# Reordering the queues of SP, ScalarE, VectorE and GpSimd in the attention stage of a fused cross-attention and ffn kernel

## Chip, cores and metric

One core of a Trainium2 chip. The metric is the time of one execution on the device, in microseconds (us). The engines are called PE (TensorE), DVE (VectorE), ACT (ScalarE), POOL (GpSimd) and SP (SyncE, which here only issues DMAs).

## What is computed

One transformer layer in float32 on x of shape (128, 128, 256), with a context of the same shape. The attention is by correlation: for each batch and each channel, K and Q are correlated over the 128 positions through a Fourier transform, the four largest values and their lags are taken, and V is rolled inside each head by lag modulo 16 and mixed with the softmax of the four values.

```python
def xattn(queries, keys, values, wq, wk, wv, wo):      # 16 heads of 16 channels
    Q = (queries @ wq).reshape(Bv, Lv, H, Dh).transpose(0, 2, 3, 1)
    ...                                                # K, V the same way
    corr = jnp.fft.irfft(jnp.fft.rfft(Q, axis=-1) * jnp.conj(jnp.fft.rfft(K, axis=-1)), n=Lv, axis=-1)
    top_vals, top_idx = jax.lax.top_k(corr, k_top)     # k_top = 4
    w = jax.nn.softmax(top_vals, axis=-1)
    for i in range(k_top):
        gather_idx = (t[None, None, :] - top_idx[..., i]) % Dh
        rolled = jnp.take_along_axis(V, gather_idx[..., None], axis=2)
        out = out + w[..., i, None] * rolled
    return out.transpose(0, 2, 1, 3).reshape(Bv, Lv, D_MODEL) @ wo

x = x + xattn(layernorm(x), ctx, ctx, wq, wk, wv, wo)
x = x + ffn(layernorm(x), W_in, b_in, W_out, b_out)    # exact gelu, 1024 hidden, 8 and 16 bit quantization
```

## The kernel before

The kernel has three stages. The first, attention, goes over 64 pairs of batches (PAIRS). The second is the first matmul of the ffn with its gelu (L640), over 32 quads, and the third is the second matmul (L671). The diff touches the first alone.

All of the attention stage is unrolled. Each engine has its own queue, run in order, and each queue is written as a sequence of steps `step(t)` followed by a drain written out by hand. In a step an engine works on several pairs at once, each in another phase: `take_k(t - 1)` is the work take_k on pair t-1. Semaphores, one for each kind of work, count how many pairs are through. `wait(eng, S["xt_ready"], p)` holds the engine's queue until p pairs are through, and so holds everything written behind it. The order inside a step is thus a choice by hand, and the same waits hold whatever the order is.

The way of a pair p through the stage:

- SP loads the turned context into `cturn` (load_turned), the turned x into `xturn` (load_x_turned) and x (load_x). `cturn` and `xturn` are single buffers: load_turned(p) waits until mix_ct has read pair p-1 (`ct_mixed` >= p), load_x_turned(p) until low_xt has read pair p-1 (`xt_ready` >= p). x has eight buffers.
- POOL forms sums and differences of the context halves (mix_ct), ACT rounds them to 16 bit (high_ct), POOL takes the rest (low_ct). high_xt and low_xt do the same for x.
- PE projects: project_k, project_v, project_q (L478, L523, L491). ACT copies the results out (take_k, take_v, take_q_half), and the DVE forms both halves of q with the layernorm's scale (mix_q).
- PE transforms (transform, L509), ACT copies (take_q), the DVE multiplies (products), POOL adds (add_terms), PE transforms back (inverse, L564).
- The DVE finds the four largest values and their places (top_values, top_places, head_lags), makes a one-hot table of the lags (one_hot), and POOL and ACT make the exponentials (take_shift, exponent). The DVE weighs and sums (sum_ex, weigh_hot, invert_sum, sum_hot, mask_sum, spread_weights) and turns the result (turn_weights, which gives `bt_done`).
- SP spreads it over the blocks of the matrix `mt` with four small DMAs (spread_blocks). The last five pairs are spread by ACT.
- PE applies it to V (attend, L535), ACT and POOL split the result (high_ot, take_ot, low_ot), PE projects it (project_out, L548), the DVE adds x (residual), SP stores that (store_x1).
- Then comes the second layernorm. POOL forms minus the mean (minus_mean2), ACT the squares, POOL both layernorms' scales (scale_both, for the second one of pair p and the first one of pair p+6), ACT normalizes (normalize2), the DVE takes the largest magnitude (magnitude). statistics1 and moments1 on the DVE belong to the first layernorm.

In steps 10 to 32 the DVE also works on the ffn weights (weights(t)), in steps 22 to 45 ACT does, and in steps 4 to 12 SP loads them, with one transposing DMA at step 38.

PE's step is the same before and after: project_k(t), project_v(t), project_q(t), project_out(t-4), attend(t-3), transform(t), inverse(t-1).

POOL's step is low_ct(t-1), mix_ct(t), low_xt(t-1), low_ot(t-5), minus_mean2(t-6), take_shift(t-3), scale_both(t-7), add_terms(t-2).

Of the kernel before, what the change touches and what calls it, by code (L numbers as in the profile page):

```python
# [32 lines left out]
W_STEP = 10  # L33
AHEAD = 6
# [58 lines left out]
def xattn_ffn_kernel(nc, x, x_turned, ctx_turned, wq, wk, wv, wo, w_in, b_in, w_out, b_out, table, inv_table, out, x1_dram, h_dram):  # L93
# [8 lines left out]
    PAIRS = B // 2  # L102
# [8 lines left out]
    with ExitStack() as ctx:  # L111
# [197 lines left out]
        def _(sp):  # L309
# [38 lines left out]
            def step(t):  # L348
                if active(t, 4):
                    spread_blocks(t - 4)  # L350
                load_turned(t + 1)
                if t > 0:
                    load_x_turned(t)
                if active(t, 6):
                    store_x1(t - 6)
                load_x(t + 1)
                if t == 1:
                    sp.dma_start(inv32[:, :, :], inv_table).then_inc(S["direct_in"], 16)
                c = 2 * (t - W_LOAD)
                if 0 <= c < FC:  # L360
                    sp.dma_start(w_in_raw[:, c:c + 2], w_in.rearrange("(c p) d -> p c d", p=P)[:, c:c + 2]).then_inc(S["w_in_loaded"], 16)
                if FC <= c < 2 * FC:
                    sp.dma_start(w_out_raw[:, c - FC:c - FC + 2], w_out.rearrange("(c p) n -> p c n", p=P)[:, c - FC:c - FC + 2]).then_inc(S["w_out_in"], 16)
                if t == W_LOAD + FC:
                    sp.dma_start(b_in_sb[:, :], b_in.rearrange("(c p) -> p c", p=P), allow_slow_non_contiguous=True).then_inc(S["b_in_in"], 16)
                    sp.dma_start(b_out_sb[:, :], b_out.rearrange("(a n) -> a n", a=1).broadcast_to([P, D])).then_inc(S["b_out_in"], 16)
                if t == W_STEP + 28:
                    sp.wait_ge(S["w_in_staged"], FC // 2)
                    sp.dma_start_transpose(win16.rearrange("p f c n -> p (f c) n"), w_in_q.rearrange("p c d -> p (c d)")).then_inc(s_win, 16)

            for t in range(PAIRS - 1):
                step(t)
            load_x_turned(PAIRS - 1)
            store_x1(PAIRS - 7)
# [314 lines left out]
        def _(act):  # L689
# [130 lines left out]
            def step(t):  # L820
                if active(t, 6):
                    squares(t - 6)
                if active(t, 1):
                    take_k(t - 1)
                if active(t, 3):
                    exponent(t - 3)
                if active(t, 1):
                    take_v(t - 1)
                if active(t, 0):
                    high_ct(t)  # L830
                    if t == 0:
                        high_w(1)
                if active(t, 1):
                    take_q_half(t - 1)
                if active(t, 7):
                    normalize2(t - 7)
                if active(t, 0):
                    high_xt(t)
                if active(t, 4):
                    high_ot(t - 4)  # L840
                    take_ot(t - 4)
# [10 lines left out]
            for t in range(PAIRS - 1):  # L852
                step(t)
            squares(PAIRS - 7)
            take_k(PAIRS - 2)
            exponent(PAIRS - 4)
            take_v(PAIRS - 2)
            high_ct(PAIRS - 1)
            take_q_half(PAIRS - 2)
# [4 lines left out]
            normalize2(PAIRS - 8)  # L864
            take_q_half(PAIRS - 1)
            squares(PAIRS - 6)
# [4 lines left out]
            take_q(PAIRS - 1)  # L871
            spread_blocks(PAIRS - 4)
# [96 lines left out]
        def _(pool):  # L969
# [74 lines left out]
            def step(t):  # L1044
# [8 lines left out]
                if active(t, 6):  # L1053
                    minus_mean2(t - 6)
                if active(t, 3):
                    take_shift(t - 3)
                scale_both(t - 7)
# [9 lines left out]
            scale_both(PAIRS - 8)  # L1067
            low_ot(PAIRS - 6)
            take_shift(PAIRS - 4)
# [54 lines left out]
        def _(dve):  # L1124
# [229 lines left out]
            def step(t):  # L1354
                if active(t, 3):
                    top_values(t - 3)
                if active(t, 2):
                    products(t - 2)
                if active(t, 3):
                    top_places(t - 3)  # L1360
                    head_lags(t - 3)
                    one_hot(t - 3)
                    sum_ex(t - 3)
                    weigh_hot(t - 3)
                    invert_sum(t - 3)
                    sum_hot(t - 3)
                    mask_sum(t - 3)
                if active(t, 1):
                    mix_q(t - 1)
                if active(t, 3):  # L1370
                    spread_weights(t - 3)
                    turn_weights(t - 3)
                if active(t, 0):
                    statistics1(t)
                    moments1(t)
                if active(t, 5):
                    residual(t - 5)
                if active(t, 7):
                    magnitude(t - 7)
# [9 lines left out]
            for t in range(PAIRS - 1):  # L1389
                step(t)  # L1390
            top_values(PAIRS - 4)
            products(PAIRS - 3)
            top_places(PAIRS - 4)
            statistics1(PAIRS - 1)
            moments1(PAIRS - 1)
            head_lags(PAIRS - 4)
            one_hot(PAIRS - 4)
            sum_ex(PAIRS - 4)
            weigh_hot(PAIRS - 4)
            invert_sum(PAIRS - 4)  # L1400
            sum_hot(PAIRS - 4)
            mask_sum(PAIRS - 4)
            mix_q(PAIRS - 2)
            spread_weights(PAIRS - 4)
            turn_weights(PAIRS - 4)
            residual(PAIRS - 6)
            products(PAIRS - 2)
            top_values(PAIRS - 3)
            mix_q(PAIRS - 1)
            magnitude(PAIRS - 8)  # L1410
            top_places(PAIRS - 3)
            head_lags(PAIRS - 3)
            one_hot(PAIRS - 3)
            sum_ex(PAIRS - 3)
            weigh_hot(PAIRS - 3)
            invert_sum(PAIRS - 3)
# [213 lines left out]
```

## Time and profile before

| | us |
|---|---|
| median of 3 runs (1052.38 to 1053.79) | 1052.56 |
| the profiled execution, its own time | 1052.56 |
| its span, first to last instruction | 1050.7 |
| attention stage, to the first matmul of L640 | 581.80 |
| from there to the end of the span | 468.9 |

| busy in the whole span | us | share |
|---|---|---|
| PE | 1020.9 | 97% |
| DVE | 985.4 | 94% |
| ACT | 885.6 | 84% |
| POOL | 516.1 | 49% |

The span is one execution on the chip. An engine's busy time is the union of its instructions. Matmuls overlap, and their ends are modelled, so PE's busy time hides short gaps; the starts of its blocks show them. POOL has almost nothing to do after the attention stage, and its share is an average over both.

### The profile page before, as it was taken

How to read it: one execution, taken by the hardware profiler on the slowest of the kernel's cores; microseconds unless marked ns; L12 is line 12 of the kernel's file. 1: busy time of each engine (PE TensorE's matmuls, PEld its weight loads, DVE VectorE, ACT ScalarE, POOL GpSimd, SP SyncE). 2: the span in 40 equal slices, each digit the busy share in tenths (PEclk: the TensorE clock that was granted, in tenths of full speed). 3: DMA queues.
4: the chain of work that ended last, by engine and by line, in shares of the span. 5: the costliest groups of instructions: out<-in, count | busy, mean ns of one | idle time of the engine just before them, and what ended most of it. 6: DMA issues, size and time to landing. Idle time of an engine off the chain costs nothing. (4 is left out here: it accounts for less than half of the span.)

```text
span 1050.7 us, 30275 instructions
## 1 busy us (share of the span) xinstructions
PE 1020.9 (97%) x9870; PEld 763.5 (73%) x9870; DVE 985.4 (94%) x2838; ACT 885.6 (84%) x1569; POOL 516.1 (49%) x742
## 2 busy tenths in 40 slices
PE   6899999999999999999988999999999999999998
PEld 5788888888888888888866444444444888888887
DVE  4899999999999999999978999999997999999998
ACT  4578787888888888888867788888888999999996
POOL 6799888998999999999965300000001000000000
PEclk9999999999999999999998999999999999999999
DMA  5345444343345444444421598999989999999995
GB/s 174 117 159 164 147 127 138 120 148 125 130 144 150 131 131 129 137 150 142 129 75 52 172 326 305 318 305 298 296 305 365 346 359 350 362 349 358 351 354 198
DMA packets 145111, 226.82 MB, mean 216 GB/s; under 512 B 76256, under 2 KB 87520, under 8 KB 140896
## 3 DMA queue, kind: packets, MB, share of 16 engines
q1 hardware_dynamic: 143600, 224.00, 62.7%
q8 instruction: 65, 1.06, 0.4%
q10 hardware_dynamic: 1392, 1.31, 0.4%
q14 instruction: 54, 0.44, 0.1%
HBM read 121.26 MB, written 83.89 MB: 195 GB/s over the span
## 5 line engine op out<-in xcount | busy, mean ns | idle before, releaser
L671 PE MATMUL sums<-wout,arena 128*128 128x256 f16 x2048 | 229.7, 273 | 1.2 <-DVE arena L1552 1.2
L671 PEld LDWEIGHTS sums<-wout,arena 128*128 128x128 f16 x2048 | 197.0, 98 | 32.4 <-DVE arena L1545 7.3
L1552 DVE SCALAR_TENSOR_TENSOR arena<-arena,wout_rel 128x512 f16<-128x512 int16 x256 | 180.3, 745 | 2.0 <-ACT arena L942 0.9
L640 PE MATMUL sums<-arena,win 128*128 128x512 f16 x512 | 115.9, 379 | 0.7 <-DVE arena L1497 0.7
L640 PE MATMUL bank<-arena,win 128*128 128x512 f16 x512 | 115.7, 379 | 0.0
L1516 DVE TENSOR_REDUCE hmax_all<-arena 128x1 f32<-128x1024 f32 x96 | 111.3, 1211 | 2.9 <-ACT arena L899 2.9
L1113 POOL CAST store_x<-one 128x1 bf16<-128x1 f32 x1 | 0.2, 193 | 218.8 <-DVE one L1534 218.8
L942 ACT ACTIVATE arena<-arena,wout_rel 128x512 f16<-128x512 int16 x159 | 106.2, 706 | 0.0
L899 ACT ACTIVATE arena<-sums,b_in_sb,z_scale 128x512 f32<-128x512 f32 x128 | 97.5, 778 | 9.7 <-PE sums L640 5.1
L935 ACT ACTIVATE arena<-arena,one 128x1536 int16<-128x1536 f32 x63 | 99.2, 1575 | 4.5 <-DVE arena L1552 3.0
L491 PE MATMUL sums<-store_x,arena 128*128 128x256 f16 x768 | 94.2, 272 | 2.8 <-ACT arena L691 2.8
L478 PE MATMUL sums<-store_x,arena 128*128 128x256 f16 x768 | 96.1, 275 | 0.0
L548 PE MATMUL sums<-store_x,arena 128*128 128x256 f16 x762 | 94.6, 274 | 0.4 <-POOL arena L1027 0.4
L640 PEld LDWEIGHTS sums<-arena,win 128*128 128x128 f16 x512 | 50.0, 98 | 61.6 <-issue 1.2
L523 PE MATMUL bank<-arena,store_x 128*128 128x256 f16 x768 | 94.3, 273 | 0.3 <-DVE store_x L1157 0.3
L640 PEld LDWEIGHTS bank<-arena,win 128*128 128x128 f16 x512 | 50.1, 98 | 60.4
L766 ACT ACTIVATE store_x<-arena 128x256 f32<-128x256 f32 x118 | 59.0, 500 | 41.3 <-POOL arena L982 41.3
L691 ACT ACTIVATE arena<-bank 128x512 f16<-128x512 f32 (+1 forms) x130 | 77.5, 597 | 17.8 <-PE bank L535 15.0
L491 PEld LDWEIGHTS sums<-store_x,arena 128*128 128x128 f16 x768 | 72.1, 98 | 17.4 <-issue 7.4
L564 PEld LDWEIGHTS bank<-inv,arena 64*128 64x128 f32 x1024 | 63.4, 190 | 26.4 <-issue 26.4
L1015 POOL TENSOR_TENSOR arena<-arena 128x512 f32<-128x512 f32 x64 | 81.2, 1269 | 2.3 <-DVE arena L1270 2.0
L478 PEld LDWEIGHTS sums<-store_x,arena 128*128 128x128 f16 x768 | 70.6, 98 | 16.2 <-issue 1.0
(152 smaller groups left out, 2376.3 us busy)
## 6 DMA issues: line engine op xcount, KB each, us to landing
hidden_scratch<-arena SPq DMA_DIRECT2D x32, 1536.0 KB, 5.5
arena<-hidden_scratch SPq DMA_DIRECT2D x64, 768.0 KB, 6.7
arena<-in_ctx_turned SPq DMA_DIRECT2D x64, 256.0 KB, 2.9
arena<-in_x_turned SPq DMA_DIRECT2D x64, 256.0 KB, 3.2
arena<-in_x SPq DMA_DIRECT2D x64, 256.0 KB, 3.6
x_scratch<-arena SPq DMA_DIRECT2D x64, 256.0 KB, 3.4
arena<-x_scratch SPq DMA_DIRECT2D x32, 512.0 KB, 5.8
out<-arena SPq DMA_DIRECT2D x31, 512.0 KB, 4.3
```

Source lines behind the costliest of these rows:

```text
L478: last = nc.tensor.matmul(bank[1][:, b * D:(b + 1) * D], ct16[:, i, c, b * P:(b + 1) * P], w16[:, j, 3, c, :], start=c == 0 and k == 0, st ...
L491: last = nc.tensor.matmul(bank[1][:, b * D:(b + 1) * D], xt16[:, i, c, b * P:(b + 1) * P], w16[:, j, 0, c, :], start=c == 0 and k == 0, st ...
L523: last = nc.tensor.matmul(bank[7][:, e * D:(e + 1) * D], w16[:, j, 1, c, e * P:(e + 1) * P], ct16[:, i, c, :].rearrange("p (s b j) -> p b ...
L548: last = nc.tensor.matmul(pair(7)[:, 1, :] if p == PAIRS - 1 and b == 1 else pair(0)[:, b, :], ot16[p % 2][:, i, c, b, :], w16[:, j, 2, c, :],
L640: last = nc.tensor.matmul(bank[f][:, :].rearrange("p (n t) -> p n t", n=4), win16[:, f, c, :], xt[q % 3][:, s, :, c, :], start=s == 0 and ...
L671: last = nc.tensor.matmul(bank[m * 2 + k // 2][:, k % 2 * D:(k % 2 + 1) * D], gbuf[:, s, f, k * P:(k + 1) * P], wout16[:, f, :], start=f = ...
L899: nc.scalar.activation(dst, bank[b][:, :], ACT.Gelu, bias=b_in_sb[:, f:f + 1], scale=z_scale[:, f:f + 1]).then_inc(S[done], 1)
L935: nc.scalar.activation(hq[:, a:b, :].rearrange("p f t -> p (f t)"), src, ACT.Copy, scale=h_up).then_inc(S["c_hq"], 1)
L942: nc.scalar.activation(gbuf[:, 0, f, :], hq[:, f, :], ACT.Copy, scale=wout_rel[:, f:f + 1]).then_inc(S["c_hi_act"], 1)
L1015: nc.gpsimd.tensor_tensor(csum, prod[:, :, 0, :], prod[:, :, 1, :], ALU.add).then_inc(S["sums_done"], 1)
L1516: V.tensor_reduce(hmax[:, bass.ds(q, 1), k], halls[m][:, 2 * k:2 * k + 2, :], AX_XY, ALU.max, apply_absolute_value=True).then_inc(S["b_max ...
L1552: V.scalar_tensor_tensor(gbuf[:, 1, f, :], hq[:, f, :], wout_rel[:, f:f + 1], gbuf[:, 0, f, :], ALU.mult, ALU.subtract).then_inc(S["c_lo"], 1)
```

## The change

The orders inside the steps are changed on SP, ACT, POOL and the DVE, together with the drains that belong to them. Each piece of work and each wait stays as it is; some work is done one step later than before: on the DVE the weighing and turning of a pair (t-4 instead of t-3) and moments1 (t-1 instead of t), on SP the spreading (t-5 instead of t-4), the storing (t-7 instead of t-6). The loads of SP are written for pair t instead of t+1.

```diff
@@ SP @@
             def step(t):
-                if active(t, 4):
-                    spread_blocks(t - 4)
-                load_turned(t + 1)
-                if t > 0:
+                if active(t, 7):
+                    store_x1(t - 7)
+                if active(t, 0) and t >= X_FIRST:
+                    load_x(t)
+                if active(t, 5):
+                    spread_blocks(t - 5)
+                if active(t, 0) and t > 0:
+                    load_turned(t)
+                if active(t, 0) and t > 0:
                     load_x_turned(t)
-                if active(t, 6):
-                    store_x1(t - 6)
-                load_x(t + 1)
+                if 0 < t < X_FIRST:
+                    load_x(t)
...
             for t in range(PAIRS - 1):
                 step(t)
+            store_x1(PAIRS - 8)
+            load_x(PAIRS - 1)
+            spread_blocks(PAIRS - 6)
+            load_turned(PAIRS - 1)
+            store_x1(PAIRS - 7)
             load_x_turned(PAIRS - 1)
-            store_x1(PAIRS - 7)
@@ ACT @@
             def step(t):
-                if active(t, 6):
-                    squares(t - 6)
                 if active(t, 1):
                     take_k(t - 1)
-                if active(t, 3):
-                    exponent(t - 3)
-                if active(t, 1):
                     take_v(t - 1)
+                if active(t, 7):
+                    normalize2(t - 7)
                 if active(t, 0):
                     high_ct(t)
...
+                if active(t, 3):
+                    exponent(t - 3)
                 if active(t, 1):
                     take_q_half(t - 1)
-                if active(t, 7):
-                    normalize2(t - 7)
+                if active(t, 6):
+                    squares(t - 6)
                 if active(t, 0):
                     high_xt(t)
@@ POOL @@
+                scale_both(t - 7)
                 if active(t, 3):
                     take_shift(t - 3)
-                scale_both(t - 7)
@@ DVE @@
             def step(t):
+                if active(t, 4):
+                    weigh_hot(t - 4)
+                if active(t, 4):
+                    invert_sum(t - 4)
+                    sum_hot(t - 4)
+                    mask_sum(t - 4)
+                if active(t, 1):
+                    moments1(t - 1)
+                if active(t, 4):
+                    spread_weights(t - 4)
                 if active(t, 3):
                     top_values(t - 3)
+                if active(t, 4):
+                    turn_weights(t - 4)
                 if active(t, 2):
                     products(t - 2)
                 if active(t, 3):
                     top_places(t - 3)
                     head_lags(t - 3)
-                    one_hot(t - 3)
-                    sum_ex(t - 3)
-                    weigh_hot(t - 3)
-                    invert_sum(t - 3)
-                    sum_hot(t - 3)
-                    mask_sum(t - 3)
                 if active(t, 1):
                     mix_q(t - 1)
-                if active(t, 3):
-                    spread_weights(t - 3)
-                    turn_weights(t - 3)
                 if active(t, 0):
                     statistics1(t)
-                    moments1(t)
+                if active(t, 3):
+                    one_hot(t - 3)
+                if active(t, 7):
+                    magnitude(t - 7)
                 if active(t, 5):
                     residual(t - 5)
-                if active(t, 7):
-                    magnitude(t - 7)
+                if active(t, 3):
+                    sum_ex(t - 3)
```

The new constant X_FIRST is 3. In the drains of ACT, POOL and the DVE the same pieces stand in another order. PE's queue is not changed.

## Rows read from the trace of the kernel before

**Rows 1.** Busy time by stretch: the window, its length, then each engine's busy us.

```profile
300.00:400.00 100.00, 100.00 (x1250) 83.78 (x1246) 97.92 (x407) 86.82 (x204) 93.17 (x133) 1.00 0.46 141
```

**Rows 2.** Timeline of PE, one settled step (start us, us, what).

```profile
309.10 1.48 PE L478 MATMUL sums<-store_x,arena 128*128 128x256 f16 x12
310.42 1.47 PE L523 MATMUL bank<-arena,store_x 128*128 128x256 f16 x12
...
314.35 1.06 PE L535 MATMUL bank<-arena,store_x 128*128 128x128 f32 x8
...
317.46 1.48 PE L478 MATMUL sums<-store_x,arena 128*128 128x256 f16 x12
```

**Rows 3.** Timeline of PE, project_k of two steps in the stretch of the DVE's weights.

```profile
231.87 1.48 PE L478 MATMUL sums<-store_x,arena 128*128 128x256 f16 x12
...
240.51 1.48 PE L478 MATMUL sums<-store_x,arena 128*128 128x256 f16 x12
```

**Rows 4.** Timeline of SP's DMA issues: start us, how long SP was at it, count.

```profile
31.68 3.84 SPq L337 DMA_DIRECT2D arena<-arena  x4
35.56 0.58 SPq L324 DMA_DIRECT2D arena<-in_ctx_turned  x1
...
310.79 0.43 SPq L328 DMA_DIRECT2D arena<-in_x_turned  x1
311.26 0.43 SPq L341 DMA_DIRECT2D x_scratch<-arena  x1
311.74 0.43 SPq L320 DMA_DIRECT2D arena<-in_x  x1
...
516.10 2.42 SPq L337 DMA_DIRECT2D arena<-arena  x4
...
524.45 3.13 SPq L337 DMA_DIRECT2D arena<-arena  x4
527.63 0.58 SPq L324 DMA_DIRECT2D arena<-in_ctx_turned  x1
```

**Rows 5.** The view of the DMAs: KB each, median us from issue to landing.

```profile
arena<-in_ctx_turned SPq DMA_DIRECT2D x64, 256.0 KB, 2.9
...
arena<-arena SPq DMA_DIRECT2D x236, 16.0 KB, 1.8
```

**Rows 6.** Timeline of POOL: the first half of mix_ct, and low_xt.

```profile
306.11 0.73 POOL L1022 TENSOR_TENSOR arena<-arena 128x256 f32<-128x256 f32 x1 [0.17 <-POOL arena L1031]
...
307.49 1.16 POOL L1035 TENSOR_TENSOR arena<-arena 128x512 f16<-128x512 f32 x1
```

**Rows 7.** Timeline of ACT: take_v, high_ct, take_q_half, normalize2.

```profile
311.93 0.60 ACT L736 ACTIVATE store_x<-bank 128x512 f32<-128x512 f32 x1 [0.27 <-PE bank L523]
312.43 0.62 ACT L691 ACTIVATE arena<-arena 128x512 f16<-128x512 f32 x1
313.25 0.47 ACT L730 ACTIVATE arena<-sums,arena 128x256 f32<-128x256 f32 x1 [0.19 <-PE sums L491]
313.62 1.08 ACT L772 ACTIVATE store_x<-arena 128x256 f32<-128x256 f32 x2
```

**Rows 8.** Timeline of the DVE: products, head_lags, mix_q, spread_weights, turn_weights.

```profile
310.03 0.67 DVE L1269 TENSOR_TENSOR arena<-arena,sums 128x512 f32<-128x512 f32 x1
...
312.40 0.18 DVE L1349 TENSOR_SCALAR sums<-arena 128x16 int32<-128x16 int32 x1
...
314.04 0.87 DVE L1260 SCALAR_TENSOR_TENSOR arena<-sums,arena 128x256 f32<-128x256 f32 x2
314.82 0.28 DVE L1246 TENSOR_TENSOR arena<-arena,sums 128x128 f32<-128x128 f32 x1
315.13 0.31 DVE L1253 STREAM_TRANSPOSE arena<-arena 128x128 f32<-128x128 f32 x1
```

**Rows 9.** The granted clock of a stretch of the fill (before the DMA share), and a stall of PE in it.

```profile
30.00:35.00 5.00, 3.69 (x54) 2.71 (x55) 3.52 (x15) 1.37 (x3) 2.96 (x4) 0.78 0.04 10
...
31.31 0.42 PE L509 MATMUL sums<-arena,cst 64*32 64x256 f32 x4 [1.95 <-DVE arena L1260]
```

More of the change, by code:

```diff
@@ L33 @@
 W_STEP = 10
+X_FIRST = 3
 AHEAD = 6
@@ L853, in _ @@
                 step(t)
-            squares(PAIRS - 7)
[L855 to L859, printed above, removed]
+            take_k(PAIRS - 2)
+            normalize2(PAIRS - 8)
+            exponent(PAIRS - 4)
+            high_ct(PAIRS - 1)
+            take_v(PAIRS - 2)
+            take_q_half(PAIRS - 2)
+            squares(PAIRS - 7)
             high_xt(PAIRS - 1)
@@ L863, in _ @@
             spread_blocks(PAIRS - 5)
-            normalize2(PAIRS - 8)
             take_q_half(PAIRS - 1)
-            squares(PAIRS - 6)
             exponent(PAIRS - 3)
@@ L871, in _ @@
             take_q(PAIRS - 1)
+            squares(PAIRS - 6)
             spread_blocks(PAIRS - 4)
@@ L1067, in _ @@
             scale_both(PAIRS - 8)
+            take_shift(PAIRS - 4)
             low_ot(PAIRS - 6)
-            take_shift(PAIRS - 4)
             add_terms(PAIRS - 3)
@@ L1354, in step @@
             def step(t):
+                if active(t, 4):
[8 more added lines that the diff above has]
+                    spread_weights(t - 4)
                 if active(t, 3):
                     top_values(t - 3)
+                if active(t, 4):
+                    turn_weights(t - 4)
                 if active(t, 2):
@@ L1390, in _ @@
                 step(t)
+            weigh_hot(PAIRS - 5)
+            invert_sum(PAIRS - 5)
+            sum_hot(PAIRS - 5)
+            mask_sum(PAIRS - 5)
+            moments1(PAIRS - 2)
+            spread_weights(PAIRS - 5)
             top_values(PAIRS - 4)
@@ L1393, in _ @@
             top_places(PAIRS - 4)
+            mix_q(PAIRS - 2)
+            magnitude(PAIRS - 8)
+            sum_ex(PAIRS - 4)
+            head_lags(PAIRS - 4)
             statistics1(PAIRS - 1)
+            one_hot(PAIRS - 4)
+            turn_weights(PAIRS - 5)
             moments1(PAIRS - 1)
-            head_lags(PAIRS - 4)
-            one_hot(PAIRS - 4)
-            sum_ex(PAIRS - 4)
+            residual(PAIRS - 6)
+            invert_sum(PAIRS - 4)
             weigh_hot(PAIRS - 4)
-            invert_sum(PAIRS - 4)
             sum_hot(PAIRS - 4)
[L1402 to L1407, printed above, removed]
             top_values(PAIRS - 3)
             mix_q(PAIRS - 1)
-            magnitude(PAIRS - 8)
+            products(PAIRS - 2)
             top_places(PAIRS - 3)
+            mask_sum(PAIRS - 4)
+            sum_ex(PAIRS - 3)
             head_lags(PAIRS - 3)
+            spread_weights(PAIRS - 4)
             one_hot(PAIRS - 3)
-            sum_ex(PAIRS - 3)
+            invert_sum(PAIRS - 3)
             weigh_hot(PAIRS - 3)
-            invert_sum(PAIRS - 3)
+            turn_weights(PAIRS - 4)
             sum_hot(PAIRS - 3)
```

## Prediction

> **What bounds the kernel now.** I read four things in turn: the busy times by stretch, PE's order of time inside one step, the DMA queue of SP, and the chain that ended last. From 100 to 540 us, the attention stage, four engines are nearly full at once: PE 100, DVE 98, POOL 93, ACT 87 of 100 us [rows 1]. A busy PE need not be a bound PE, so look at the starts. In a settled step project_k starts at 309.10 and again at 317.46, 8.36 us later, and each block starts as soon as the one before it has issued (project_v 1.32 us behind project_k), with no idle time noted [rows 2]. So there a step is PE's own work, 8.36 us. Between 101 and 292 us the step is longer, 8.64 us [rows 3]: in those steps the DVE also reduces a block of the ffn weights, and PE waits for mix_q. After 582 us the chain runs through PE alone (L640, L671), in code that the diff leaves alone. So only attention can move, and the prediction is the new length of a step.
>
> The SP queue looks idle for about half of a step, and that is what misleads. Every DMA of a step is issued there, in order, and each holds SP for some time: 0.47 us from load_x_turned to store_x1, 0.48 us on to load_x, and far more for the four small DMAs of spread_blocks [rows 4]. Over the 59 times that they are issued here, first of them to the load_turned behind, I count 2.46 to 3.88 us, mean 2.88 (first, last and a short one in [rows 4]).
>
> **The change, part by part.** No instruction is added or removed in a step; the orders of SP, ACT, DVE and POOL change, PE's doesn't.
>
> *DVE.* Weighing, masking and turning the weights of a pair go to the next step. Four instructions no longer stand right behind the one that they wait for (one_hot, weigh_hot, turn_weights, moments1). What that is worth: an instruction without such a wait starts 0.09 us before the one ahead ends (mix_q at 314.04 lasts 0.87, the next starts 0.78 later), turn_weights starts 0.03 us after it [rows 8], so 0.11 to 0.12 us each, 0.45 us in a step. DVE then needs at most 8.36 - 0.45 = 7.91 us, and with the weights' reduction (8.64 - 8.36 = 0.28 us more) 8.19, under PE's 8.36. Alone this would give the 7 us of the long steps back (24 steps by 0.28). The Trainium skill, VectorE: DVE Perf Modes, "The DRAIN you can't avoid", says that a semaphore between chained operations costs nothing extra; by it this part gives 0, and the faster rival below would come out at the time of before. The two starts just quoted speak against it, where a wait leaves the next instruction 0.12 us later.
>
> *ACT.* normalize2 (1.08 us), high_ct (0.62) and exponent now stand between take_v and take_q_half. project_v starts at 310.42, take_v at 311.93; before, take_q_half started at 313.25 [rows 2, 7]. New: 311.93 + 0.50 + 0.99 + 0.52 + 0.10 = 314.04, so it is 0.8 us later. mix_q took its q_half from 313.72 and started at 314.04, so 0.3 us of that is cover, and the end of mix_q had about 0.2 us more before PE felt it: 0.3 us of stall per step, if nothing worse holds PE. That is the price of this part by itself: 8.67 us a step.
>
> *SP, the part that decides.* load_x_turned(t) waits for xt_ready >= t, which low_xt(t-1) gives. On POOL low_xt(t-1) stands right behind mix_ct(t), and mix_ct(t) waits for load_turned(t). Before, SP issued load_turned(t+1) and then load_x_turned(t), a pair earlier, so this never closed. Now load_turned(t) and load_x_turned(t) stand together, and behind them, in order, store_x1(t-6), load_x(t+1), the four DMAs of spread_blocks(t-4), then load_turned(t+1). SP stands at load_x_turned(t) until the load in front of it has landed and POOL is through two operations; all else is queued behind. It is a loop of one step:
> - load_turned issued to landed, 2.9 [rows 5], and to POOL 0.04
> - mix_ct to the start of low_xt, 1.38, and low_xt 1.16 [rows 6], back to SP 0.04
> - load_x_turned 0.47, store_x1 0.48, load_x 0.47 [rows 4]
> - spread_blocks to the next load_turned, mean 2.88 [rows 4]
>
> Sum 9.82 us; 0.08 for issues that are slow now and then: 9.9 us a step against PE's 8.36. PE idles about 1.5 us in each, ahead of attend, and DVE's gain is hidden under that.
>
> Bounds of the loop: spreads always at 2.46 give 9.4; landings of 3.3 (contention) and spreads of 3.3 (issued behind three 256 KB transfers instead of into a quiet queue, which no row shows) give 10.6. I take the mean, as the transfers ahead have 4 us to land before load_turned is issued.
>
> The Trainium skill, DMA: Bandwidth & Descriptors, "Anatomy of one DMA", counts about 2.0 us fixed per DMA plus the bytes at 436 GB/s. For 16 KB that is 2.04 us, and the trace's median of 1.8 [rows 5] agrees roughly; summed by it alone, with nothing for the issuing queue, the loop would be some 5.2 us and no bound. The trace's spacing of issues speaks against leaving the queue out.
>
> *POOL.* scale_both ahead of take_shift: 1.6 us moved, no new wait; POOL has 0.6 us of slack a step, and in the new step more. 0.
>
> *Fill and drain.* load_turned of pairs 2 to 5 stands behind a wait and loads that it did not have; pair 5's, at 35.56 before [rows 4], I put at 38.5: +3. Once the loop holds, PE follows load_turned about 1 us closer: -1. The drain's order changes on three engines; its work doesn't: 0, within 5 either way.
>
> *Sum.* load_turned(5) to load_turned(63) took 527.63 - 35.56 = 492.1 us in 58 steps [rows 4]. New: 58 x 9.9 = 574.2, less two steps without store_x1 (0.9), plus the ten DMAs for weights, biases and the transposing load that now stand inside the loop, at 0.47 each (4.7) = 578.0. That is +85.9; with +3 and -1, +88. The profiled execution took 1052.56 us (span 1050.7), which is also the median of the runs: 1140.6, say **1141 us**.
>
> **Rivals.**
> - *A two-step chain through attend holds before the SP loop does.* project_v, the ACT chain above (4.14 us to the start of mix_q), DVE from mix_q to the end of turn_weights (7.91 - 2.70 + 0.31 = 5.52, where 2.70 is turn_weights, products, top_places and head_lags [rows 8]), four DMAs landing (2.88 - 0.6 + 1.8 = 4.1, and 0.2), and PE from attend back to project_v (8.36 - 3.93 = 4.43): 18.4 for two steps, 9.2 each. For: it is there whatever SP does. Against: 9.9 is longer. It gives 58 x 9.2 - 492 + 7 = +49, **1101**.
> - *Issues cost SP little when it runs behind, and DMAs land sooner.* If both chains shrink under 8.67, the ACT order is left: 58 x 8.67 - 492 = +11, **1063**. Against: every spacing in [rows 4].
> - *The gate.* PE idle 1.5 us in each step might lower its clock. Three stalls of 1.6 to 1.95 us in the fill (the longest in [rows 9]) brought it to a mean of 0.78 over 5 us. In the SP loop PE has 1.5 us of room, which covers that; twice as much would push a step to 10.5 and more: **1176 and up**.
> - *Faster.* DVE's 0.45 us takes the long steps to PE's 8.36, and neither SP nor ACT holds anything: 58 x 8.36 - 492 = -7, **1045**. The point from which it decides is a loop under 8.48 us, the mean step of now; for it SP's eight issues would have to take 2.9 us instead of 4.3. No row comes near.
> - *No change*: the new order is hidden in full; the same condition, narrower still.
>
> **How the numbers follow.** SP loop as sized 0.80; attend chain 0.08; clock or slower landings 0.05; ACT order only 0.03; faster 0.03; none 0.01. Predicted is the first. The range takes its bounds, 9.4 and 10.6 us (1112 to 1181), and the attend chain, with the fill's and drain's 5: 1097 to 1186. Within 0.2% (2 us) is what this kernel's runs can't tell from no change: faster 0.03, same 0.01, slower 0.96.
>
> **What would show it.** The steps of project_k 9.4 to 10.6 us apart from about 50 us on, the same in the stretch of the long steps as after it. PE idle ahead of attend (L535), up to 1.5 us, with SP's last spread DMA landing just before it. On SP load_x_turned issued some 5.5 us behind load_turned, not 0.6. POOL idle ahead of mix_ct (L1022), released by the DMA of in_ctx_turned. DVE's busy share down, and ahead of mix_q a wait. If POOL never waits for that DMA and PE waits only at transform (L509), the SP step failed and the ACT one is left; if the step is 8.36, both did. The stages after 582 us should move as a block.

## The result, and the profile after

The changed kernel took 1127.15 us (median of four runs, 1124.18 to 1129.44) against 1052.78 for the one before (median of four, one more than the three ahead of the prediction): a ratio of 1.0703, with a 95% interval of 1.0677 to 1.073. It is slower by 7%, 74 us. The forecast was 1141, in a range of 1097 to 1186.

The span grew from 1050.7 to 1123.3 us, by 72.6. The first matmul of the ffn (L649 now, L640 before) starts at 654.36, where it was 581.80: 72.6 later. What comes after lasts 468.9 us in both. So the whole loss is in the attention stage.

First SP's queue, a settled step and the start of the next (start us, how long SP was at it, line, count):

```profile
312.59 0.58 SPq L325 DMA_DIRECT2D arena<-in_ctx_turned  x1
318.08 0.33 SPq L329 DMA_DIRECT2D arena<-in_x_turned  x1
318.46 0.76 SPq L342 DMA_DIRECT2D x_scratch<-arena  x1
319.26 0.43 SPq L321 DMA_DIRECT2D arena<-in_x  x1
319.79 2.41 SPq L338 DMA_DIRECT2D arena<-arena  x4
322.24 0.58 SPq L325 DMA_DIRECT2D arena<-in_ctx_turned  x1
```

L325 is load_turned, L329 load_x_turned, L342 store_x1, L321 load_x, L338 spread_blocks. From load_turned at 312.59 SP issues nothing until load_x_turned at 318.08, 5.49 us later; everything behind it follows without a pause, and the next load_turned goes out at 322.24. In [rows 4] load_x_turned, store_x1 and load_x stood 0.47 and 0.48 us apart with nothing to wait for. What load_x_turned waits for is on POOL:

```profile
315.52 0.73 POOL L1031 TENSOR_TENSOR arena<-arena 128x256 f32<-128x256 f32 x1 [1.57 <-DMA arena<-in_ctx_turned]
316.21 0.73 POOL L1032 TENSOR_TENSOR arena<-arena 128x256 f32<-128x256 f32 x1
316.89 1.16 POOL L1044 TENSOR_TENSOR arena<-arena 128x512 f16<-128x512 f32 x1
```

mix_ct (L1031, L1032) stands idle until the load has landed, 2.93 us after its issue; low_xt (L1044) follows and ends at 318.05, 0.03 ahead of SP's next issue. That closes the loop. In [rows 6] mix_ct waited 0.17 us for POOL's own work. PE in the same step:

```profile
307.31 1.49 PE L487 MATMUL sums<-store_x,arena 128*128 128x256 f16 x12
308.63 1.47 PE L532 MATMUL bank<-arena,store_x 128*128 128x256 f16 x12
...
311.25 1.47 PE L557 MATMUL sums<-store_x,arena 128*128 128x256 f16 x12
313.78 1.16 PE L544 MATMUL bank<-arena,store_x 128*128 128x128 f32 x8 [1.06 <-DMA arena<-arena]
```

The four projections follow each other as in [rows 2]; attend (L544) then waits for the last spread DMA of its pair. The waits of the whole stretch from 100 to 500 us (us in total, times, longest us) and the busy times of its last 200 us (columns as in [rows 1]: the window, its length, busy us of PE, of PE's weight loads, DVE, ACT and POOL, the granted clock, the DMA share, GB/s) say the same:

```profile
DVE arena L1269 <- ACT arena L739: 60.6, 41, 2.0
POOL arena L1031 <- DMA arena<-in_ctx_turned: 55.9, 41, 3.8
PEld bank L544 <- DMA arena<-arena: 53.3, 40, 3.3
ACT arena L700 <- PE sums L487: 51.3, 41, 2.1
```

```profile
300.00:400.00 100.00, 87.98 (x1017) 71.00 (x1016) 78.51 (x337) 71.55 (x169) 76.89 (x109) 0.95 0.41 118
400.00:500.00 100.00, 91.62 (x1093) 75.20 (x1090) 82.69 (x356) 72.64 (x172) 81.60 (x117) 1.00 0.41 122
```

The waits come once in each of the 41 steps or nearly so, and no engine is full any more: PE 88 and 92 of 100 us, DVE 79 and 83, ACT 72 and 73, POOL 77 and 82, against 100, 98, 87 and 93 in [rows 1]. By number of microseconds the DVE's wait ahead of mix_q (L1269) leads the list, and it is not the cause: it is released by ACT (take_q_half, L739), which stands behind take_k (L700), which waits for project_k. Only the chain says which wait closes a loop. The chain that ended last, one step of it without its shortest pieces (start us, us, what):

```profile
585.49 2.88 DMA arena<-in_ctx_turned
...
588.45 0.73 POOL arena L1031
...
589.83 1.16 POOL arena L1044
...
591.00 0.33 SPq L329
...
591.38 0.43 SPq L342
...
591.86 0.43 SPq L321
...
592.38 0.51 SPq L338
...
592.94 0.60 SPq L338
...
593.58 0.59 SPq L338
...
594.21 0.59 SPq L338
...
594.85 2.88 DMA arena<-in_ctx_turned
```

There is the whole loop, 9.36 us, and no PE, DVE or ACT in it: the transfer of the turned context, mix_ct and low_xt on POOL, then seven issues of SP, 0.33 to 0.60 us each, and the transfer of the next pair.

How the 72.6 us come together, by starts in the two traces:

| | before | after | more |
|---|---|---|---|
| load_turned(5) issued | 35.56 | 39.16 | 3.6 |
| from it to load_turned(63), 58 steps | 492.1 | 565.2 | 73.2 |
| from there to project_k(62) | 7.15 | 4.84 | -2.3 |
| from there to the ffn's first matmul | 47.0 | 45.1 | -1.9 |

The mean step of project_k(4) to (62) was 8.48 us and is 9.73. It is 9.66 in the stretch where the DVE also works on the ffn weights (pairs 11 to 33) and 9.65 after it (pairs 34 to 60); before it was 8.67 and 8.36.

### The profile page after: what moved, and what is told of

Its sections match the earlier page's. It is cut to its first block, busy times and chain, and to the rows that moved or that the text cites. A ratio compares the mean times of both kernels' runs of the same rounds, so it can differ in the third digit from the quotient of the medians.

```text
span 1123.3 us, 30275 instructions
## 1 busy us (share of the span) xinstructions
PE 1036.5 (92%) x9870; PEld 766.1 (68%) x9870; DVE 970.3 (86%) x2838; ACT 880.5 (78%) x1569; POOL 515.6 (46%) x742
## 3 DMA queue, kind: packets, MB, share of 16 engines
q8 instruction: 65, 1.06, 0.4%
## 4 chain that ended last, share of the span: by engine, by line
PE 43%; SPq 9%; DMA 7%; POOL 5%; issue 2%; DVE 1%; ACT 1%; DVEq 0%; POOLq 0%; ACTq 0%
PE sums L680 20%; PE sums L649 10%; PE bank L649 10%; DMA arena<-in_ctx_turned 7%; SPq L338 5%; POOL arena L1044 3%; POOL arena L1031 2%; SPq L342 1%; SPq L321 1%; PE sums L686 1%; SPq L329 1%; POOL arena L1032 1%; PE bank L573 0%; DMA arena<-arena 0%; PE bank L544 0%
## 5 line engine op out<-in xcount | busy, mean ns | idle before, releaser
L1269 DVE SCALAR_TENSOR_TENSOR arena<-sums,arena 128x256 f32<-128x256 f32 x128 | 56.0, 479 | 95.8 <-ACT arena L739 95.8
L544 PE MATMUL bank<-arena,store_x 128*128 128x128 f32 x512 | 73.8, 287 | 64.0 <-DMA arena<-arena 60.2
L544 PEld LDWEIGHTS bank<-arena,store_x 128*128 128x128 f32 x512 | 62.0, 191 | 80.8 <-DMA arena<-arena 76.5
L649 PE MATMUL sums<-arena,win 128*128 128x512 f16 x512 | 115.9, 379 | 0.7 <-DVE arena L1519 0.7
L649 PE MATMUL bank<-arena,win 128*128 128x512 f16 x512 | 115.7, 379 | 0.0
L700 ACT ACTIVATE arena<-sums 128x512 f32<-128x512 f32 x66 | 39.3, 598 | 85.0 <-PE sums L487 82.9
L700 ACT ACTIVATE arena<-bank 128x512 f16<-128x512 f32 (+1 forms) x130 | 77.3, 596 | 35.3 <-PE bank L544 33.0
L649 PEld LDWEIGHTS sums<-arena,win 128*128 128x128 f16 x512 | 49.9, 98 | 61.6 <-issue 1.2
L649 PEld LDWEIGHTS bank<-arena,win 128*128 128x128 f16 x512 | 50.1, 98 | 60.4
L1031 POOL TENSOR_TENSOR arena<-arena 128x256 f32<-128x256 f32 x64 | 47.2, 737 | 91.7 <-DMA arena<-in_ctx_turned 91.7
```

The lines of the kernel that those rows point to most:

```text
L544: last = nc.tensor.matmul(bank[7][:, :].rearrange("p (c h b i k) -> p c h b i k", c=2, h=2, b=2, i=4)[:, c, :, b], vt[:, p, c, 1 - b, :], ...
L649: last = nc.tensor.matmul(bank[f][:, :].rearrange("p (n t) -> p n t", n=4), win16[:, f, c, :], xt[q % 3][:, s, :, c, :], start=s == 0 and ...
L700: nc.scalar.activation(dst, src, ACT.Copy).then_inc(S[done], 1)
```

## The experiments

Each kernel was timed beside the kernel before on the same chip, and the ratio is to that. Steps are the mean spacing of project_k's starts: in the stretch of the DVE's weights (pairs 11 to 33), after it (34 to 60), and over pairs 4 to 62. Times are medians. The same function has another line number in each kernel; where one matters the text names the function. "Step" in an edit means `step(t)` of the engine named; all else is as in the kernel the edit starts from.

| | starts from | us | ratio (interval) | steps |
|---|---|---|---|---|
| sp_only | before | 1123.43 | 1.0664 (1.0641 to 1.0687) | 9.58, 9.66, 9.67 |
| sp_undone | after | 1109.66 | 1.0537 (1.0511 to 1.0563) | 9.63, 9.50, 9.49 |
| pool_swap | after | 1093.95 | 1.0388 (1.0364 to 1.0412) | 9.20, 9.16, 9.14 |
| spread8 | after | 1285.83 | 1.2204 (1.217 to 1.2238) | 12.42, 12.49, 12.41 |
| dve_only | before | 1113.95 | 1.0597 (1.0567 to 1.0628) | 9.70, 9.50, 9.57 |
| act_only | before | 1101.52 | 1.0449 (1.0422 to 1.0476) | 9.35, 9.29, 9.28 |
| pool_only | before | 1052.73 | 0.9994 (0.9979 to 1.0009) | 8.61, 8.36, 8.46 |
| dve_same_step | before | 1053.44 | 0.9987 (0.9971 to 1.0003) | 8.58, 8.45, 8.48 |
| act_exponent_kept | act_only | 1065.61 | 1.0103 (1.0083 to 1.0122) | 8.76, 8.63, 8.67 |
| dve_loads_first | dve_only | 1067.26 | 1.012 (1.01 to 1.0141) | 8.91, 8.78, 8.82 |
| dve_gapless | before | 1049.14 | 0.9952 (0.9938 to 0.9967) | 8.47, 8.39, 8.42 |
| dve_gapless_pool | dve_gapless | 1046.99 | 0.9933 (0.9915 to 0.995) | 8.42, 8.36, 8.38 |

**sp_only.** SP's new step and drain; ACT, POOL and DVE as before.

```diff
-                    spread_blocks(t - 4)
-                load_turned(t + 1)
-                if t > 0:
-                    load_x_turned(t)
+                if active(t, 5):
+                    spread_blocks(t - 5)
+                if active(t, 0) and t > 0:
+                    load_turned(t)
+                if active(t, 0) and t > 0:
+                    load_x_turned(t)
```

> The kernel before with SP's new order alone (its step and its drain). The SP loop by itself (load_turned lands, mix_ct, low_xt, load_x_turned, store_x1, load_x, spread_blocks): project_k 9.7 us apart, as in the changed kernel, 1120 to 1130 us; POOL waits ahead of mix_ct for the DMA. Rival, that the later turning on the DVE and the attend chain make the slowdown and SP's order only follows: 8.4 to 8.7 us a step, 1050 to 1065.

SP's queue in it, one step:

```profile
399.72 0.58 SPq L325 DMA_DIRECT2D arena<-in_ctx_turned  x1
405.22 0.33 SPq L329 DMA_DIRECT2D arena<-in_x_turned  x1
...
409.09 0.58 SPq L325 DMA_DIRECT2D arena<-in_ctx_turned  x1
```

The same 5.50 us between load_turned and load_x_turned, and a step of 9.37 us where no issue was slow. SP's order alone makes the loop and nearly all of the loss, with every other engine in its old order.

**sp_undone.** The other way round: all of the change but SP's.

> The changed kernel with SP's old order. The SP loop is then cut. If it was all that held, the ACT order is left: 8.67 us a step, 1063, or PE's 8.36, 1045. If chains of two steps stand close behind it: the one through turn_weights, spread_blocks, load_turned, mix_ct, low_xt, low_ot, scale_both, normalize2, high_ct, take_q_half, mix_q is 18.5 us by the rows of the changed kernel, 9.25 a step, so 1127 - 58 x 0.5 = 1098.

Expected were 9.25 us and 1098; it came to 9.49 and 1109.66. So the change without its costliest part still loses 5.4%, more than the attend chain would make. What waits, from 300 to 500 us:

```profile
ACT arena L692 <- DMA arena<-in_x_turned: 34.9, 21, 2.9
DVE arena L1261 <- ACT arena L731: 27.7, 21, 1.7
```

The first is high_xt, which waits for load_x_turned, the second mix_q behind take_q_half. In the old SP step spread_blocks(t-4) stands ahead of load_turned and load_x_turned. The new DVE step turns the weights late, so the loads behind it go out late, and high_xt holds ACT until one has landed. The rows of one turn of it close a second loop, of two steps (starts, us): high_xt 411.53; low_xt 412.24, low_ot and scale_both on POOL; normalize2 416.29, for which ACT had stood idle 0.67 us, then high_ct, exponent and take_q_half 417.92; mix_q 418.40, turn_weights 423.61, spread_blocks 423.93, load_x_turned 427.01, and high_xt again at 430.19. That is 18.66 us, 9.3 a step, against a mean of 9.49. It goes through SP's issues too, by another order.

**pool_swap.** All of the change, and on POOL low_xt(t-1) ahead of mix_ct(t), so that load_x_turned(t) no longer depends on load_turned(t).

```diff
-                if active(t, 0) and t > 0:
-                    mix_ct(t)
                 if active(t, 1):
                     low_xt(t - 1)
+                if active(t, 0) and t > 0:
+                    mix_ct(t)
```

> The changed kernel, but in POOL's step low_xt(t-1) stands ahead of mix_ct(t), so that load_x_turned(t) no longer waits for the landing of load_turned(t). The SP loop is cut in another place. Behind it stands the chain through attend, 17.8 us for two steps by the rows of the changed kernel (4.1 to mix_q, 5.5 to the end of turn_weights, 3.7 to attend, 4.5 to project_v), 8.9 a step: 1127 - 58 x 0.84 = 1079. If nothing stands behind the loop: 1045 to 1063. If the wait of load_x_turned isn't the cause: 1127, unchanged.

Two neighbours on POOL, exchanged, take 33 us off. Load_x_turned is now issued 3.83 us behind load_turned:

```profile
442.23 0.58 SPq L325 DMA_DIRECT2D arena<-in_ctx_turned  x1
446.06 0.33 SPq L329 DMA_DIRECT2D arena<-in_x_turned  x1
...
446.99 0.43 SPq L321 DMA_DIRECT2D arena<-in_x  x1
448.85 2.41 SPq L338 DMA_DIRECT2D arena<-arena  x4
451.30 0.58 SPq L325 DMA_DIRECT2D arena<-in_ctx_turned  x1
```

SP now waits ahead of spread_blocks (447.42 to 448.85), for the DVE. The step fell to 9.14, not to the 8.9 expected, and a third loop of one step holds it, through ACT and POOL: low_xt at 444.87, mix_ct 445.99, low_ot 447.36, scale_both 448.66; on ACT normalize2 waits for that scale, then come high_ct, exponent, take_q_half, squares, high_xt, and low_xt again at 453.94. That is 9.07 us. Such a circle was there before too, as normalize2 stood ahead of high_xt in the old order as well. The new ACT order lengthens it: high_ct, exponent, take_q_half and squares, 1.96 us here (451.28 to 453.24), now stand between the two.

**spread8.** All of the change, with each of the four spread DMAs cut in two of 16 partitions: eight issues, the same bytes. The wait of PE for them counts accordingly. It prices SP's issues by themselves.

```diff
                 for i in range(4):
-                    part = slice(32 * i, 32 * i + 32)
-                    sp.dma_start(mt[part, i], blocks[part]).then_inc(s_mt, 16)
+                    for h in range(2):
+                        part = slice(32 * i + 16 * h, 32 * i + 16 * h + 16)
+                        sp.dma_start(mt[part, i], blocks[part]).then_inc(s_mt, 16)
```

> The changed kernel with each of the four DMAs of spread_blocks cut in two of 16 partitions: four more issues a step, 0.62 us each. In the SP loop they count in full: +2.5 us a step, project_k 12.2 us apart, 1127 + 144 = 1271. If the chain of two steps through attend were the bound they would count by half: +1.2, 1199. If the issues cost nothing and only landings did: 1127.

```profile
406.12 0.58 SPq L325 DMA_DIRECT2D arena<-in_ctx_turned  x1
411.51 0.33 SPq L329 DMA_DIRECT2D arena<-in_x_turned  x1
...
413.27 4.94 SPq L339 DMA_DIRECT2D arena<-arena  x8
418.25 0.58 SPq L325 DMA_DIRECT2D arena<-in_ctx_turned  x1
```

Eight issues hold SP for 4.94 us, four for 2.43, and the step grew by 2.7, from 9.73 to 12.41. Nothing that moves data or computes was made larger. A rival in which the landing of the data alone made the loop would have left the step near 9.7. This is the clearest sign that issue time counts in full there: 2.5 us more a step were expected.

**dve_only.** DVE's new step with the drains of after on the three compute engines; SP, ACT and POOL step as before.

> The kernel before with the DVE's new step (and the changed kernel's drains on the DVE, ACT and POOL, which have to fit it); SP whole and the steps of ACT and POOL as before. The chain of two steps through attend, with take_q_half in its old place: 3.3 to mix_q, 5.5, 3.7, 4.5, so 17.0, 8.5 a step, and 8.65 where the weights stand in it: 1055 to 1062. Rival, that the DVE's order only saves its gaps: PE's 8.36 in every step, 1045.

A clear miss: 1113.95 where 1055 to 1062 was expected, and 9.57 us a step where the DVE's own time was to be at most 8.65. What waits, from 300 to 500 us, and SP's queue:

```profile
ACT arena L692 <- DMA arena<-in_x_turned: 35.5, 22, 3.1
DVE arena L1261 <- ACT arena L731: 25.8, 21, 1.7
...
PE sums L492 <- ACT arena L692: 18.5, 15, 1.6
```

```profile
402.92 0.43 SPq L321 DMA_DIRECT2D arena<-in_x  x1
407.66 2.41 SPq L338 DMA_DIRECT2D arena<-arena  x4
410.12 0.58 SPq L325 DMA_DIRECT2D arena<-in_ctx_turned  x1
410.74 0.43 SPq L329 DMA_DIRECT2D arena<-in_x_turned  x1
```

It is the loop of sp_undone in the main: SP stands idle from 403.35 to 407.66 ahead of spread_blocks, with both loads behind it, and high_xt waits for one of them. In the old ACT order the way from high_xt on to take_q_half shows as PE's wait ahead of project_q (L492).

**dve_loads_first.** dve_only with the two loads ahead of spread_blocks in SP's old step, which tests that reading.

```diff
-                if active(t, 4):
-                    spread_blocks(t - 4)
                 load_turned(t + 1)
                 if t > 0:
                     load_x_turned(t)
+                if active(t, 4):
+                    spread_blocks(t - 4)
```

> As dve_only, but in SP's step load_turned(t+1) and load_x_turned(t) stand ahead of spread_blocks(t-4). If dve_only's 9.6 us a step come from those loads standing behind a spread that waits for the late turn_weights, this gives the chain through attend that was first worked out: 8.5 to 8.7 us a step, 1055 to 1062. If the late turning costs that much by itself, through attend: 1110, unchanged.

1067.26: dve_only lost 59.7 us against the kernel before beside it, this one 13.3, so 46 us were loads behind a late spread. The step is 8.82, 0.12 more than the top of the expected range. What is left is the late turning itself (attend waited for a spread DMA in 13 of some 23 steps between 300 and 500 us, 8.0 us in total by PE's weight loads) and a wait ahead of mix_q (16.0 us in 22).

**act_only and act_exponent_kept.** ACT's new step alone, and the same with exponent left between take_k and take_v. The edit from the first to the second:

```diff
                 if active(t, 1):
                     take_k(t - 1)
+                if active(t, 3):
+                    exponent(t - 3)
+                if active(t, 1):
                     take_v(t - 1)
...
-                if active(t, 3):
-                    exponent(t - 3)
                 if active(t, 1):
                     take_q_half(t - 1)
```

> The kernel before with ACT's new step (drain as before). take_q_half comes 0.8 us later, of which 0.3 us ends up as a stall of PE ahead of transform: 8.65 us in every step, 1062. Rival, that ACT's idle time hides it: 1053.

> The kernel before with ACT's new step, but exponent back between take_k and take_v. act_only took 9.3 us a step because the DVE's old order has sum_ex ahead of mix_q, and exponent stood behind high_ct. With exponent early again only the late take_q_half is left: 0.68 us later, 0.2 us of it seen by PE: 8.55 us a step, 8.7 with the weights, about 1060. If the wait of sum_ex for exponent isn't what cost it: 1101, unchanged.

act_only missed too: 9.28 us a step, not 8.65. From 300 to 500 us:

```profile
DVE arena L1217 <- ACT arena L720: 21.7, 22, 1.1
PE sums L510 <- DVE arena L1261: 19.0, 22, 1.0
```

In the DVE's old order sum_ex (L1217) stands ahead of mix_q, and sum_ex waits for exponent (L720), which is late now: 1 us in each step, which PE feels ahead of transform (L510). With exponent back in its place the time is 1065.61, a little over the 1060 expected. The step is 8.63 outside the stretch of the DVE's weights, where it was 8.36, and 8.76 in it, where it was 8.67. So the late take_q_half costs 0.27 us a step where the DVE has no weights to work on, and 0.09 where it has.

**pool_only.** POOL's new step and drain on their own.

> The kernel before with POOL's new order: scale_both ahead of take_shift. Nothing on the path moves: 1053, within 1 us. Rival: exponent comes 1.6 us later and holds take_v and high_ct behind it, 8.4 to 8.6 us a step, 1055 to 1065.

No difference, as expected: 0.9994, with 1 inside the interval.

**dve_same_step and dve_gapless.** Both leave every piece of the DVE's work in its step and change the order inside it alone, so that fewer instructions stand right behind the one they wait for. The first puts statistics1 ahead of one_hot and residual ahead of turn_weights; the second keeps turn_weights early.

> The kernel before; only the DVE's step is in another order, and no work goes to another step. statistics1 stands between head_lags and one_hot, moments1 between sum_ex and weigh_hot, mix_q right behind weigh_hot, residual between spread_weights and turn_weights. That takes four waits for the instruction right ahead out of the order, 0.45 us a step, and mix_q ends where it did. PE's 8.36 us in the 24 long steps too: 1052.8 - 6.7 = 1046. Rival, that a wait between two DVE instructions costs nothing extra: 1053.

> The kernel before; only the DVE's step is in another order, with no work in another step, and with mix_q and turn_weights no later than before: sum_ex between head_lags and one_hot, invert_sum between one_hot and weigh_hot, mask_sum ahead of sum_hot, residual between statistics1 and moments1. The order needs 8.1 us against 8.3 before, 8.4 with the weights against 8.65: 5 us less in the long steps, 1048. If the order with statistics1 ahead of one_hot gained nothing because the DVE's gaps aren't what makes the long steps: 1053.

The order of dve_gapless, from head_lags on:

```python
head_lags(t - 3); sum_ex(t - 3); one_hot(t - 3); invert_sum(t - 3)
weigh_hot(t - 3); mask_sum(t - 3); sum_hot(t - 3); mix_q(t - 1)
spread_weights(t - 3); turn_weights(t - 3)
statistics1(t); residual(t - 5); moments1(t); magnitude(t - 7)
```

dve_same_step missed: 1053.44, no difference, where 1046 was expected. By the means it gains in the long steps (8.58 against 8.67) and loses as much in the others (8.45 against 8.36), but the means hide two things. 13 of its 22 long steps take PE's 8.36 us, and none did before, so the DVE's order does give the 0.3 us back. And 7 of the 49 steps from pair 11 to 60 take 8.94 to 9.92 us. The rows of one of them, of 9.06 us:

```profile
441.83 3.72 SPq L338 DMA_DIRECT2D arena<-arena  x4
...
449.38 0.63 ACT L692 ACTIVATE arena<-arena 128x512 f16<-128x512 f32 x1 [1.18 <-DMA arena<-in_x_turned]
...
454.30 1.47 PE L492 MATMUL sums<-store_x,arena 128*128 128x256 f16 x12 [0.55 <-ACT arena L692]
```

turn_weights behind residual leaves the spread and the loads behind it little time to spare. When the spread then holds SP for 3.72 us, and not 2.41, high_xt waits for its load and PE for high_xt. In the longest, of 9.92 us, high_xt waited 2.04 us for its load though no spread was slow. The other five were not followed. dve_gapless has the long steps at 8.47 and the others at 8.39, and is faster by half a percent: 1049.14, near the 1048 expected. Its gain comes without moving turn_weights back.

**dve_gapless_pool.** The same with POOL's new step and drain.

> dve_gapless with POOL's new order (scale_both ahead of take_shift) as well: 1048, the same as dve_gapless within 1 us, since POOL's order by itself moved nothing.

1046.99, 0.9933 (0.9915 to 0.995): 0.7% faster than the kernel before, and 7% faster than the changed one. Against dve_gapless alone the two intervals overlap, so what POOL's order adds there stays open.

## Why the prediction was right, and where its steps missed

**What bounds the kernel, before and after.** Right. The loss lies in the length of a step of the attention stage, and the stages after it moved as a block (468.9 us in both). The busy times of [rows 1] are those of 300 to 400 us; over the whole of 100 to 540 us they are PE 99%, DVE 98, POOL 92 and ACT 83, which changes nothing.

**The SP loop.** Shown, from four sides: by its rows in the changed kernel, by SP's part alone (9.67 a step), by the exchange on POOL that opens it (9.14) and by doubled issues (12.41). The signs that were named came: load_x_turned 5.49 us behind load_turned where 5.5 was said, mix_ct released by the DMA, attend waiting for a spread DMA, a wait ahead of mix_q, the same step with and without the weights' reduction.

**Its size.** 9.9 us a step were forecast, and the loop went from load_turned(5) to (63) in 565.2 us, where the sum said 578.0. Term by term, in us:

| | forecast | at 312.59 | mean of 58 steps |
|---|---|---|---|
| load_turned to mix_ct | 2.94 | 2.93 | 3.01 |
| mix_ct and low_xt, back to SP | 2.58 | 2.56 | 2.56 |
| load_x_turned to spread_blocks | 1.42 | 1.71 | 1.69 |
| spread_blocks to the next load_turned | 2.88 | 2.45 | 2.48 |

The mis-sized term is the last. I took the mean of before, 2.88; in the changed kernel it is 2.49 over 59 times (2.45 to 2.87), 0.39 less, some 23 us in 58 steps. The slow spreads are gone: 23 of 59 held SP for over 3 us before, none does after. The other terms gave back 10 of these: 4 by transfers that landed late (2.60 to 3.75 us to mix_ct), less 1 on POOL, and 7 in the third row. That row holds the ten extra DMAs, for which the forecast had 3.8 us net of the stores that fall away, and slow issues, for which it had 4.6. Ten single issues of load_turned, store_x1 and load_x took over 1 us, where 0.43 to 0.58 is usual, and the step of the transposing load took 11.83 us. 12.8 us remained. The forecast's lower bound for the spreads, 2.46, would have been the better value. The issues of SP in the loop are seven, not the eight that the prediction names once; its sum is not touched by that.

**Fill and drain.** +3.6 where +3 was said. Behind load_turned(63) the forecast had -1; -2.3 and -1.9 came. With the loop's 12.8 us that is the gap: 88 - 72.6 = 15.4 = 12.8 + 3.2 - 0.6. The median of the runs stands 1.8 us higher against the kernel before than the two spans do.

**The DVE part by itself.** Missed. I priced it as a gain of 7 us and saw only that it shortens DVE's time. Moving turn_weights a step back also makes spread_blocks late, and in the old SP order two loads stand behind it: 60 us by dve_only. It was hidden in the forecast because the change moves those loads too. The same oversight is in the attend rival: it went on to attend and left out what SP queues behind the spreads. 9.2 was forecast for the changed kernel without the SP loop, and sp_undone, which leaves that loop out by SP's old order, is at 9.49. pool_swap at 9.14 is near 9.2 by luck: its rows close through normalize2 and not through attend.

**The waits inside the DVE's order** are a cost. What the changed kernel itself saves by them no run shows, as its DVE waits for others in every step. In the changed kernel the turning of weights, now behind top_values, starts before that ends (318.41, when MAX8 had run 0.80 of 0.89 us), against 0.03 us after in [rows 8]:

```profile
317.61 0.89 DVE L1345 MAX8 arena<-bank 128x8 f32<-128x128 f32 x4
318.41 0.29 DVE L1262 STREAM_TRANSPOSE arena<-arena 128x128 f32<-128x128 f32 x1
```

dve_gapless took 0.20 us from each long step and 0.5% from the time, and dve_same_step brought most long steps to PE's 8.36. The Trainium skill, VectorE: DVE Perf Modes, "The DRAIN you can't avoid", has a chain of copies take the same time with and without a semaphore between them. Taken as a rule for dependent instructions, it would leave nothing to gain by separating them; this case does not agree, 8.67 against 8.47 us a step. The same section of the Trainium skill also says that a next instruction that is not held (made to wait until all before it have finished) starts earlier, and the 0.09 us of overlap above agree with it.

**The ACT part.** For the late take_q_half 0.3 us a step were worked out, over PE's 8.36, and 0.27 were measured (8.63 by act_exponent_kept, outside the stretch of the DVE's weights). The 8.67 that its mean over all steps comes to is not a confirmation of the forecast's 8.67, since the long steps are in it. That exponent also becomes late for sum_ex was not seen, and in the DVE's old order it takes the step to 9.28. In the changed kernel sum_ex ends the DVE's step and does not feel it.

**POOL.** 0, as measured.

**The rivals.** ACT order only (1063), faster (1045) and no change are ruled out by 9.73 a step. The clock: its mean was 0.991 over the span, against 0.995, and 0.95 in one of the windows above. In windows of 10 us:

```profile
310.00:320.00 10.00, 8.94 (x109) 7.32 (x108) 8.68 (x38) 7.40 (x18) 7.95 (x12) 1.00 0.41 116
330.00:340.00 10.00, 8.25 (x88) 6.30 (x87) 6.37 (x29) 6.51 (x16) 7.83 (x12) 0.83 0.40 120
```

It is 0.83 to 0.84 in three of them (330, 370 and 390 us on), behind stalls of PE ahead of attend of 1.75, 3.05 and 1.81 us, and 1.00 around stalls of 1.06 and 1.34. From 335.5 to 338.5 us it is 0.50, the lower of its two levels, and PE's inverse takes 2.03 us and not 1.16. The DVE then waits for it, and SP for the DVE, 1.25 us ahead of spread_blocks at 338.94 and 0.79 at 400.95. So the clock did reach into the loop, by 2.0 of the 5.2 us that SP waited there in 58 steps. In spread8, where PE stood still longer, it was 0.90 to 0.91 in the windows of 100 us. The Trainium skill, DMA: Bandwidth & Descriptors, "Anatomy of one DMA", gives a fixed time and a bandwidth, fitted on DMAs that GpSimd issues; carried over to SP's, as the prediction did, they add up to a loop of 5.2 us, an estimate. spread8, with the same bytes and 2.7 us more a step, shows that the issuing queue has to be in the sum.

**Parts do not add.** Alone, SP's part makes a step of 9.67, the DVE's 9.57, ACT's 9.28; together with POOL's they make 9.73. Added to 8.48, the three excesses would give 11.6. SP's and the DVE's part each close a loop of their own, ACT's makes sum_ex wait, and in the changed kernel the longest decides.

No run leaves the attend chain as the longest in the changed kernel, so its 9.2 us was not seen. Three more things stay open: why some issues on SP take about 1 us longer, why the spreads no longer do in the changed kernel, and which of dve_loads_first's two waits makes its 8.82.

## What to carry to other kernels

Before an order in a queue is changed, take each wait in it and ask whether what releases it depends, over whatever engines, on something issued just ahead in the same queue; if so, the sum around that circle is a lower bound of the step, issue times included, and the cure is a step of distance or, as here, two neighbours exchanged on another engine. Then look for the next circle: here it stood close behind, and the exchange took the step only from 9.73 to 9.14 us. When a piece is moved later, look at what stands behind its consumer in that consumer's queue, not at the consumer alone. And try each part of a change alone before judging it: here the useful grain, separating dependent DVE instructions inside their step, was worth 0.5% (0.7% with POOL's new order), and was buried under three orders that each lost 4 to 7%.

## What was unexpected of the hardware

- The four spread DMAs landed in a median of 2.4 us (1.8 to 3.4) right behind three 256 KB transfers, and in 1.8 (1.7 to 3.5) in the kernel before [rows 5]. In pool_swap, where they go out 1.9 us behind load_x, it is 1.8 again, and in dve_gapless, in the old SP order, 2.2. So what makes them slower is not shown. It lies off the SP loop, since the next load_turned does not wait for it.
- load_x_turned held SP for 0.33 us in the changed kernel, where it is issued right after a wait, and for 0.43 before, in a row of issues. load_turned took 0.58 in most steps of both kernels.
- In the changed kernel, from 40 us to the last load_turned, PE stood still for 1.0 us or more ahead of attend 30 times. Behind the 22 stalls of up to 1.69 us the clock stayed at 1.00 for the next 4 us. Of the eight of 1.75 to 3.05 us, five were followed by a mean of 0.65 to 0.70 over 4 us, and three (1.84, 2.32 and 2.37 us) by 1.00. So a stall's length alone did not decide it.
